# Delta net: a new order of 24 places per head, the head's output placed over the next head with a second buffer, its projection in halves

**Profile.** One profiled execution on the slowest core, in us unless ns is written; L12 is line 12 of the kernel. 1 busy time (PEld: TensorE's weight loads), 2 busy tenths in 40 slices (PEclk: granted clock), 3 DMA queues, 4 the chain that ended last, 5 costly groups with the idle time before them and its releaser, 6 DMA issues. The chain is left out here.

```text
span 3098.0 us, 57695 instructions
## 1 busy us (share of the span) xinstructions
PE 2559.7 (83%) x22866; PEld 1945.8 (63%) x22866; DVE 1673.5 (54%) x3376; ACT 1116.6 (36%) x2378; POOL 372.0 (12%) x365
## 2 busy tenths in 40 slices
PE   7899879999836778787778777878777787789998
PEld 4433558999714656565565556556556566679997
DVE  4443447666443555655554566455555555476663
ACT  1123213222223444444444444444443444332321
POOL 0011000000001211211121122112112112100000
PEclk9889889999867888889888898889988888899999
DMA  1000011110011101101100110110011000111100
GB/s 45 25 1 1 21 48 55 54 54 27 4 33 25 25 8 25 25 9 25 25 22 13 27 25 8 25 25 12 23 27 25 8 18 8 33 55 55 54 27 14
DMA packets 135592, 80.85 MB, mean 26 GB/s; under 512 B 86592, under 2 KB 125008, under 8 KB 135376
## 3 DMA queue, kind: packets, MB, share of 16 engines
q1 hardware_dynamic: 135376, 77.82, 9.2%
HBM read 72.41 MB, written 5.37 MB: 25 GB/s over the span
## 5 line engine op out<-in xcount | busy, mean ns | idle before, releaser
L1425 PE MATMUL dn_ps<-xnT,dn_w 128*128 128x512 f32 x512 | 297.7, 713 | 64.1 <-DMA dn_w<-in_W_qkvz_dram 44.0
L435 ACT ACTIVATE g_h<-g_ps,g_b_now 128x512 f32<-128x512 f32 x256 | 175.0, 689 | 338.2 <-PE g_ps L459 332.4
L472 PE MATMUL g_ps<-g_w_low,g_h_high 128*128 128x256 f32 x1024 | 289.8, 283 | 0.0
L472 PE MATMUL g_ps<-g_w_high,g_h_low 128*128 128x256 f32 x1024 | 289.8, 283 | 0.0
L472 PE MATMUL g_ps<-g_w_high,g_h_high 128*128 128x256 f32 x1024 | 289.7, 283 | 0.0
L1782 DVE SCALAR_TENSOR_TENSOR dn_cv<-dn_raw,dn_cw,dn_cv 128x1024 f32<-128x1024 f32 x192 | 279.0, 1453 | 4.7
L1736 POOL TENSOR_TENSOR xn<-xn,dn_zt 128x256 f32<-128x256 f32 x128 | 99.6, 778 | 1275.8 <-DVE xn L1888 900.3
L459 PE MATMUL g_ps<-g_x_high,g_w_high 128*128 128x512 f32 x512 | 201.9, 394 | 17.8 <-DVE g_w_low L516 15.6
L1881 DVE TENSOR_TENSOR dn_state<-dn_kept,dn_ps 128x512 f32<-128x512 f32 x96 | 65.7, 685 | 256.3 <-PE dn_ps L1545 256.3
L459 PE MATMUL g_ps<-g_x_low,g_w_high 128*128 128x512 f32 x512 | 201.2, 393 | 0.0
L1531 PE MATMUL dn_ps<-dn_wv,dn_winv 64*64 64x128 f32 x896 | 84.7, 315 | 140.8 <-DVE dn_wv L1869 140.8
(11 more groups left out here) (266 smaller groups left out, 5315.1 us busy)
## 6 DMA issues: line engine op xcount, KB each, us to landing
g_w<-in_fc_dram SPq DMA_DIRECT2D x32, 1024.0 KB, 6.4
dn_w<-in_W_qkvz_dram SPq DMA_DIRECT2D x16, 768.0 KB, 4.6
dn_x<-dn_cum_rows SPq DMA_DIRECT2D x32, 256.0 KB, 3.9
dn_wout<-in_W_out_dram SPq DMA_DIRECT2D x16, 256.0 KB, 2.8
f_gate<-in_gateT_dram SPq DMA_DIRECT2D x16, 128.0 KB, 2.2
f_up<-in_upT_dram SPq DMA_DIRECT2D x16, 128.0 KB, 2.4
f_down<-in_downT_dram SPq DMA_DIRECT2D x16, 128.0 KB, 2.5
dn_blocks_rows<-dn_ge SPq DMA_DIRECT2D x128, 16.0 KB, 1.7
```

Source lines behind the costliest of these rows:

```text
L435: nc.scalar.activation(h[:, f % 4], h_b[f % 4], ACT.Gelu, bias=b1_now[u // 2][:, f:f + 1]).then_inc(h_ready, 1)
L472: last = pe.matmul(y_b[q % 2][:, 0:D], hidden[:, f, q * P:(q + 1) * P], weights[:, f, :], start=(f == 0 and n == 0), stop=(f == NF - 1 and ...
L1425: mm = pe.matmul(to, w[:, k, W_COL[u] * P:(W_COL[u] + 1) * P], m.xnT[:, k, b * T:(b + 1) * T], start=(k == 0), stop=(k == KD - 1))
```

**Old kernel.**

| what | value |
|---|---|
| time, median of 3 | 3101.94 us (3101.84 to 3110.6) |
| profiled execution, own time | 3099.75 us |
| its span | 3098.0 us |
| granted TensorE clock, mean | 0.891 |
| PE busy | 2559.7 us (83%) |
| DVE busy | 1673.5 us (54%) |
| ACT busy | 1116.6 us (36%) |
| POOL busy | 372.0 us (12%) |

**Reference program.**

```python
g = -A * softplus(a + dt_bias); beta = sigmoid(b_raw)
q, k, v = silu(causal_conv1d([q, k, v], conv_weight)); q, k = l2norm(q) * DK**-0.5, l2norm(k)
# for each head, batch and chunk of 64 tokens; attn: unit lower-triangular inverse
attn = inverse(I + tril(k_beta @ k.T * decay, -1))
def chunk_step(state, c):
    intra = where(mask_upper1, 0, q_c @ k_c.T * dm_c)
    v_prime = v_c - kcd_c @ state
    out = (q_c @ state) * ge_c + intra @ v_prime
    new_state = state * gel_c + (k_c * kd_c).T @ v_prime
    return new_state, out
core = rmsnorm(core * silu(z), norm_weight)
x = x + core.reshape(B, S, VAL_DIM) @ W_out
```

**Change tried.** The pieces of every head are put into 24 places, six to each pair of chunks, and a place holds as a rule one piece for each engine. The output of head j-1 (scale_out, turn_out, project_out) is spread over the places 0 to 23 of head j, for which `o` gets a second buffer. The projection of two chunks is made in two halves of 256 columns, each with its own addition to x, and the transposes and the projections both use bank B, which the norms use too. The tiles w16 and w16t become single buffers. The first projections of head j+2 begin in place 16 of head j. Behind the last head its output is made by itself.

```diff
+def steps_of(j):
+
+    exists = 0 <= j < HK
+    several = lambda name: lambda *ns: [(name, j, n) for n in ns] if exists else []
+    PR = lambda *ns: [("proj", j, n, "AC"[n % 2]) for n in ns] if exists else []
+    TP = lambda u, *ns: [("tap", j, u, n) for n in ns] if exists else []
+    GD = lambda *cs: [(name, j, c) for c in cs for name in ("gram", "decay")] if exists else []
+    PO = lambda n, *halves: [("project_out", j, n, q) for q in halves] if exists else []
+    ONE = lambda *names: [(name, j) for name in names] if exists else []
+    return PR, TP, GD, PO, ONE, several
+
...
-def pair_order(done, build, front, extra=[[]] * 8):
...
-    yield from extra[0]
+    yield from slots[0]
     yield from through(0, "new_values")
     yield from both("e", 0)
-    yield from extra[1]
+    yield from slots[1]
     yield from through(0, "update")
     yield from ahead(0, "turn")
-    yield from extra[2]
+    yield from slots[2]
     yield from both("z", 1)
     yield from through(1, "read_state")
-    yield from extra[3]
+    yield from slots[3]
     yield from through(1, "new_values")
     yield from both("e", 1)
-    yield from extra[4]
+    yield from slots[4]
     yield from through(1, "update")
     yield from ahead(1, "turn")
-    yield from extra[5]
-    yield from extra[6]
-
-
-def early_order(j):
-
-    PR = lambda n: [("proj", j, n, "AC"[n % 2])]
-    TP = lambda u, *ns: [("tap", j, u, n) for n in ns]
-    return [[("rows", j)] + PR(0), PR(1), PR(2) + TP(0, 0), PR(3) + TP(0, 1), TP(0, 2, 3), TP(1, 0, 1), TP(1, 2, 3)]
-
-
-def body_order(last):
...
-    for j in range(2):
...
-        yield from pair_order((j, 0), (j, 2), (j, 4), [
-            SL("k0", "k1"), SL("q") + PR(4), NM(0, 1) + PR(5), NM(2, 3) + TP(2, 0), ONE("norm_roots") + TP(2, 1),
-            ONE("coefs") + ONE("shares") + TP(2, 2), TP(2, 3)])
-        yield from pair_order((j, 2), (j, 4), (j, 6), [
-            PR(6), GD(0) + GD(2), GD(4) + GD(6) + ONE("spread"), SL("v0"), PR(7), TP(3, 0, 1), BS(0) + TP(3, 2, 3)])
-        yield from pair_order((j, 4), (j, 6), (q, 0) if prep else None, [
-            SL("v1") + BS(1), PR(8) + BS(2), PR(9) + BS(3) + ONE("gather") + ONE("unit"), PR(10), PR(11), [], ONE("mirror")])
...
-        out = [[], [], [], [], [], [("out_squares", j), ("out_norm", j)] + OUT("scale_out", 0, 1),
-               OUT("turn_out", 0) + OUT("scale_out", 2, 3) + OUT("turn_out", 1, 2) + OUT("project_out", 0) + OUT("turn_out", 3)
-               + OUT("project_out", 1, 2, 3)]
-        yield from pair_order((j, 6), (q, 0) if prep else None, (q, 2) if prep else None,
-                              [x + y for x, y in zip(early, out)])
+    yield from slots[5]
+
+
+def head_order(j):
+
+    PR, TP, GD, _, ONE, several = steps_of(j + 1)
+    SL, NM, BS = several("silu"), several("norms"), several("base")
+    PR2, TP2, _, _, ONE2, several2 = steps_of(j + 2)
+    SL2 = several2("silu")
+    _, _, _, PO, OUT, several0 = steps_of(j - 1)
+    SC, TO = several0("scale_out"), several0("turn_out")
+    slots = [
+        PR(4) + TP(1, 3) + OUT("out_squares"), PR(5) + SL("q"), NM(0, 1) + TP(2, 0), NM(2, 3) + TP(2, 1),
+        PR(6) + ONE("norm_roots") + OUT("out_norm") + TP(2, 2), PR(7) + ONE("coefs", "shares") + SC(0) + TP(2, 3),
+        TO(0) + SL("v0") + GD(0), PO(0, 0) + GD(2), PO(0, 1) + GD(4) + SC(1), TO(1) + GD(6) + ONE("spread") + TP(3, 0),
+        PO(1, 0) + TP(3, 1), PR(8) + TP(3, 2),
+        PR(9) + TP(3, 3) + BS(0), PR(10) + BS(1) + SL("v1") + SC(2), PR(11) + BS(2), PO(1, 1) + BS(3) + ONE("gather", "unit"),
+        TO(2) + PR2(0) + ONE2("rows"), PO(2, 0) + PR2(1),
+        PO(2, 1) + ONE("mirror") + TP2(0, 0), PR2(2) + TP2(0, 1), PR2(3) + TP2(0, 2) + SC(3), TO(3) + TP2(0, 3) + TP2(1, 0),
+        PO(3, 0) + TP2(1, 1) + SL2("k0"), PO(3, 1) + TP2(1, 2) + SL2("k1")]
+    here = lambda q, c: (q, c) if q < HK else None
+    yield from pair_order((j, 0), (j, 2), (j, 4), slots[0:6])
+    yield from pair_order((j, 2), (j, 4), (j, 6), slots[6:12])
+    yield from pair_order((j, 4), (j, 6), here(j + 1, 0), slots[12:18])
+    yield from pair_order((j, 6), here(j + 1, 0), here(j + 1, 2), slots[18:24])
+
+
+def whole_order():
+
+    PR, TP, _, _, ONE, several = steps_of(1)
+    SL = several("silu")
+    yield from prepare_order(0)
+    yield from [("turn", 0, 0), ("turn", 0, 1)]
+    yield from pair_order(None, (0, 0), (0, 2), [
+        PR(0) + ONE("rows"), PR(1), PR(2) + TP(0, 0), PR(3) + TP(0, 1, 2), TP(0, 3) + TP(1, 0) + SL("k0"), TP(1, 1, 2) + SL("k1")])
+    for j in range(HK):
+        yield from head_order(j)
+    _, _, _, PO, OUT, several = steps_of(HK - 1)
+    SC, TO = several("scale_out"), several("turn_out")
+    yield from OUT("out_squares", "out_norm")
+    for n in range(NCH // 2):
+        yield from SC(n) + TO(n) + PO(n, 0, 1)
...
-        w16, w16t = (slots(n, [P, NBC, C]) for n in ("w16", "w16t"))
+        w16, w16t = (sb(n, [P, NBC, C]) for n in ("w16", "w16t"))
...
-        o = m.xn[:].rearrange("p t d -> p (t d)").rearrange("p (c b n) -> p c b n", c=NCH, b=B)
+        o = [m.xn[:].rearrange("p t d -> p (t d)").rearrange("p (c b n) -> p c b n", c=NCH, b=B), sb("o1", [P, NCH, B, DK])]
...
+        projected = bB[:, 0:D]
...
-        def run(eng, step, so_far={}):
-
-
-            for t in [*prepare_order(0), *front_order(0, 0), *pair_order(None, (0, 0), (0, 2), early_order(1))]:
+        def run(eng, step):
+            for t in whole_order():
                 step(0, *t)
-            at_first = dict(so_far)
-            for i in range(LOOPS):
...
                     sp.dma_start(turned_dram.rearrange("h t n r s -> (h t n) (r s)"), turned[:].rearrange("p r s -> p (r s)")).then_inc(w16_stored, 16)
                     sp.wait_ge(w16_stored, (kh + 1) * 16)
-                    wait(sp, "E_r", 16 * (kh - 1))
-                    wait(sp, "z16", 2)
...
-                        wait(pe, "oT_r", i * 8 + so_far["turn_out"])
+                        wait(pe, "oT_r", so_far["turn_out"])
+                        wait(pe, "y_done", so_far["project_out"])
...
                         wait(pe, "w_r", stateful(i, j, c))
-                    else:
-                        wait(pe, "oT_r", kh * 4)
...
-                        if c == 0:
-                            wait(pe, "y_done", kh * 4)
-                        else:
+                        if c:
...
                     if n == 0:
-                        wait(pe, "sm_r", min(kh + 2, HK))
-                        wait(pe, "of_r", chunk(i, j, NCH))
-                    else:
-                        wait(pe, "oT_r", kh * 4 + (n - 1))
+                        wait(pe, "sm_r", min(kh + 3, HK))
+                    wait(pe, "oT_r", kh * 4 + n)
+                    wait(pe, "y_done", so_far["project_out"])
                     wait(pe, "on_r", kh * 4 + (n + 1))
                     for k in range(4):
-                        mm = pe.transpose((bB, bF)[n % 2][:, part(k)], o[:, 2 * n + k // B, k % B, :], m.ident[:])
+                        mm = pe.transpose(bB[:, part(k)], o[j % 2][:, 2 * n + k // B, k % B, :], m.ident[:])
                     mm.then_inc(s_["ot_r"], 1)
...
                 elif name == "project_out":
-                    n, = a
+                    n, q = a
                     wait(pe, "oT_r", kh * 4 + (n + 1))
-                    if n == 0:
+                    if n == q == 0:
                         pe.wait_ge(wout_loaded, kh * 16 + 16)
-                    wait(pe, "y_done", kh * 4 + (n - 1))
-                    for q in range(2):
-                        for h in range(GRP):
-                            tokens = oT[n % 2][:, h, q].rearrange("p c n -> p (c n)")
-                            mm = pe.matmul(bank[n % 2][:, q * D:(q + 1) * D], tokens, wout[:, h, :], start=(h == 0), stop=(h == GRP - 1))
+                    wait(pe, "y_done", kh * 8 + (2 * n + q))
+                    for h in range(GRP):
+                        tokens = oT[n % 2][:, h, q].rearrange("p c n -> p (c n)")
+                        mm = pe.matmul(projected, tokens, wout[:, h, :], start=(h == 0), stop=(h == GRP - 1))
                     mm.then_inc(s_["yp"], 1)
...
-                    wait(act, "yp", kh * 4 + (n - 1))
+                    wait(act, "yp", kh * 8 + 2 * (n - 1))
                     for b in range(B):
-                        src = (bB, bF)[n % 2].rearrange("p (c b h t) -> p b h c t", c=2, b=B, h=GRP)[:, b]
...
                     dve.wait_ge(w16_loaded, (kh + 1) * 16 * GRP * QUARTERS)
-                    wait(dve, "E_r", 16 * (kh - 1))
+                    wait(dve, "E_r", 16 * kh - 2)
...
                     if c == 0:
-                        wait(dve, "ot_r", kh * 4)
-                        nc.vector.tensor_copy(o[:, c], pairs(bF[:, 2 * P:4 * P])).then_inc(s_["of_r"], 1)
...
-                    nc.vector.tensor_tensor(xs, xs, pairs(bank[n % 2]), ALU.add).then_inc(s_["y_done"], 1)
+                    n, q = a
+                    wait(dve, "yp", kh * 8 + (2 * n + q) + 1)
```

(74 more changed lines are left out.)

**Outcome.** Run time went down by 8.7%.

The kernel after takes 2834.09 us (median of 4, 2829.78 to 2840.31), against 3101.89 us for the kernel before on the same chip: ratio 0.9133, 95% interval 0.9109 to 0.9157, so 268 us less. That is outside the forecast range of 2925 to 3090 us and 2.6 times the forecast gain of 102 us.

What follows compares the result with a forecast made beforehand. TensorE was taken to set the pace, by waits and work: 13.2 us a head gained less 5.7 of new waits, net 7.5, over 15 heads 112, less 10 for the last output, so 102 off: 3000 us, range 2925 to 3090.

Steps and rivals of the forecast that it cites:

- What bounds the stretch: Output projection's 384 matmuls, twelve heads in 1300 us: TensorE sets the pace, through waits as much as work; 108 us a head.
- The output no longer between the heads: Between two heads: TensorE's wait for the scaled output, 6.6 us a head, should fall by 5.5.
- The order of the preparation: In the places: one piece each cuts TensorE's waits for wv by 4.6, grams 1.2, input projections 0.4 us a head.
- the wait for wv: TensorE waiting for VectorE's wv: half of 9.2 us a head goes, 4.6, with one tap or base stage ahead.
- the input projections: TensorE's idle time before the input projections: 0.4 of 3.4 us a head comes back.
- The waits between grams: TensorE's idle time between grams: one gram to a place gives back 1.2 of 1.8 us a head.
- New waits: Bank B's chain with handshakes at eight places, and norms one place behind q's silu: 5.7 us a head lost.
- The handshakes of bank B: Bank B, from transpose to copy to two halves and additions: handshakes at eight places, part of 5.7 us a head lost.
- The silu of k0 ahead of the last update: k0's silu before the last chunk's update: if such new waits reach 15 us a head, about 3140 us; slower 0.12.
- The clock: Head's end, first eight projection matmuls, 0.41 us each against 0.22: without the idle before them, 1.5 us a head less.
- The sum: Whole kernel: net 7.5 us a head over 15 heads is 112, less 10 at the end: 102 us off, 3000 us.
- The end: Behind the last head: its output, now alone and through one bank, costs 10 us more.

**Why the prediction was right in its direction and wrong in its size.**

**The main cause.** The change gains 268 us (3101.89 to 2834.09) because TensorE, which sets the pace of the delta net, loses 13.3 us of idle time a head and does the same matmuls in 6.8 us less: it no longer stands still twice a head, for 4.8 and 6.4 us, with the clock at 1.2 GHz behind each gap. Over twelve heads with the same 12194 matmuls the stretch went from 1320.90 to 1080.15 us, TensorE's busy time from 1037.37 to 955.74 us, and its mean granted clock from 0.88 to 0.96. Neither half of the change is the cause alone: the new order of the preparation alone gave 149 us (3110.03 to 2961.43), the spread output alone 97 us (3110.03 to 3013.26).

**What bounds the stretch: right.** The prediction said that TensorE sets the pace, by its waits as much as by its work. Useless matmuls put into its two long gaps of the kernel before took no other wait away and yet made it 46 us faster (3110.03 to 3063.69), since the mean granted clock of the heads rose from 0.88 to 0.97. The time won was not lost again in waiting: outside the waits for wv and for the output TensorE idled 102.6 us in thirteen heads before and 101.4 with the filling. One reading was a little off: the prediction had 108 us a head, and between the marks of the heads it is 110.

**The output no longer between the heads: right.** Forecast were 5.5 of 6.6 us a head; the wait for the scaled output fell by 6.0, from 6.6 to 0.6 (7.4 us in thirteen heads).

**The order of the preparation: under-sized.** For the wait for wv (what VectorE makes from the state's product ahead of the new values) the prediction took half of 9.2 us, 4.6, since VectorE would have one piece ahead of wv and not two or more; it fell to 3.1 (39.8/13), by 6.1. For the input projections it counted 0.4 us; the wait for the weights' DMA (2.2 us a head) went wholly, the one for vt grew a little, and 1.8 us were won. The waits between grams went wholly, 1.8 instead of 1.2, and smaller waits gave 1.9 us that were not counted. Gross, with the 6.0 of the output, 17.6 us of idle time went (6.1 + 6.0 + 1.8 + 1.8 + 1.9), where 11.7 were forecast.

**New waits: near in their sum, by luck, and not in their parts.** Forecast were 5.7 us a head; the groups that wait after and did not before hold 4.4: the projections of z for bank A 1.3, the norms for q's silu 0.9, read_state for the state 1.0, e for the mirrored tile 1.1. Of these only the norms were named, and the reason given for them, that they come one place behind q's silu, held before the change too; new is that q's last tap stands just one place ahead of the silu. The handshakes of bank B, named as the main cost, show as no wait of the projection in these heads (0.0 us). The silu of k0 ahead of the last update, the rival by which the kernel would have taken 3140 us, never showed either: the update's matmuls wait 0.0 us.

**The clock: the term that failed most.** The prediction never named the clock. It counted 1.5 us a head of faster matmuls without the idle time before them, from one place, the first eight projection matmuls at the head's end (0.41 us each and not 0.22). The busy time fell by 6.8 us. At the head's end the granted clock reads 0.50 from the end of the gap until the first eight projection matmuls are nearly done, and the transposes ahead of them are slow too; and the gap of 6.4 us for wv at chunk 4 has a slow stretch of its own (0.66 over the 6 us behind it), which was never counted. A hint was in the trace: mean clock 0.88 over the heads, 86.6 us busy. With the two gaps of the kernel before filled the clock read 0.97 and the real matmuls took 1033.1 us, 92.7 less in thirteen heads, which is 7.1 us a head. The Trainium skill, "TensorE: Matmul & The Clock Gate", section "Part 1: The HAM clock gate", states that "the default state is throttled, and activity releases the throttle"; the trace agrees, with 0.50 behind both gaps and a mean of 0.97 over the heads with them filled.

The one place that was counted did not even pay in this kernel: the busy time of the output projection went from 106.2 to 104.9 us in twelve heads, 0.1 a head. With the gaps filled and the projection still whole it fell by 1.6 us a head (115.2 to 94.1 in thirteen), so the two halves may have taken that back; the halves were not tried alone. Most was won elsewhere: 2.3 us a head in the input projections (223.3 to 195.4 in twelve heads), 1.6 in step e of the inverses (97.3 to 78.4), 1.3 in the output's transposes.

**The sum.** Forecast net 7.5 us a head, 6.0 of idle time and 1.5 of faster matmuls; measured 20.1, that is 13.3 and 6.8. The gains were all put too low and the new waits too high, so the errors added up, 7.3 us of idle time and 5.3 of busy time a head, and carried the time out of the range.

**The end: under-sized, hidden by the rest.** The prediction gave 10 us for the last head's output standing alone. The load of W_out's next slice is issued once a head, behind a projection of the output, and marks the heads. The marks of the last heads (issue of W_out's load, and the first load of the next stage), kernel before:

```profile
2639.54 0.40 SPq L1358 DMA_DIRECT2D dn_wout<-in_W_out_dram  x1
2692.17 0.40 SPq L400 DMA_DIRECT2D g_gw<-in_gate_dram  x1
```

Kernel after (the row merges the marks of two heads, the first at 2346.17):

```profile
2346.17 45.41 SPq L1356 DMA_DIRECT2D dn_wout<-in_W_out_dram  x2
2426.42 0.37 SPq L400 DMA_DIRECT2D g_gw<-in_gate_dram  x1
```

Both first marks stand at the end of the last head but one, and there the kernel after is 293 us ahead. From there to the next stage it was 52.6 us and is 80.3: 28 us more, since the last head now carries the output of the head before it (its mark is the second of the merged row, 45.0 us on) and then its own by itself, 35.2 us with what follows.

**What to carry to other kernels.**

Where the granted clock of a stretch is well under 1, price the whole busy time of the engine at the clock it would have without its gaps, not only the matmuls right behind one gap: here two gaps cost 13 us a head as idle time and 7.1 more as clock. Where each engine works off one list in order and a recurrence goes back and forth between them, one piece per place keeps each of them near its partner: in this kernel the output spread among lumps of preparation gave 97 us, the finer preparation alone 149, both together 268. A few useless matmuls in a gap are a quick way to measure what the clock costs, before anything is reordered.

**What the runs showed of the hardware.**

The granted clock also fell in a stretch in which TensorE counts as busy, around the one-column matmuls of the norms. In the kernel after, two blocks of 64 of them stand 2.3 us apart where the clock has fallen, 1.5 us where it has not. Timeline of TensorE, one head:

```profile
1270.71 0.38 PE L1460 MATMUL dn_ps<-ident,dn_vv 128*128 128x128 f32 x2
1272.00 2.03 PE L1445 MATMUL dn_ps<-dn_ones,dn_cv 128*64 128x1 f32 x64 [0.91 <-ACT dn_cv L1620]
...
1274.57 1.12 PE L1511 MATMUL dn_ps<-dn_state,dn_qkk 128*64 128x128 f32 x8
1275.47 1.07 PE L1515 MATMUL dn_ps<-dn_state,dn_qkk 128*64 128x128 f32 x8
1276.33 3.53 PE L1445 MATMUL dn_ps<-dn_ones,dn_cv 128*64 128x1 f32 x64
```

And of another head, the stretch behind its first block (length; busy of PE, PEld, DVE, ACT, POOL; granted clock; DMA share, GB/s):

```profile
1725.00:1735.00 10.00, 10.00 (x144) 9.22 (x142) 2.64 (x7) 1.69 (x6) 0.00 (x0) 0.51 0.01 2
```

TensorE is busy all of the 10 us, at 0.51. The eight matmuls of read_state take 1.12 us where they take 0.66 in other places, and the second block 3.53 where it takes 1.98. In 9 of 13 heads the second block takes 3.5 us, in two more 2.1 to 2.2. In the kernel before, with a 2 us projection and longer chunk work between the blocks, the second block took 1.98 us in each of the six heads looked at. The wait of 0.9 us ahead of the first block is not needed for it: with one unread matmul put into that wait, the second block still took 3.5 us in 7 of 13 heads. Whether the one-column form, the waits of the chunks around it or both bring the clock down was not tried.
